# Queries of an attention stage turned by a transposing DMA, and a PSUM ring that holds scores alone

### Which function is being tuned?

```python
x = x + _L1_xattn_ref(_layernorm(x, axis=-1), ctx_2048, L1_xattn_Wq, L1_xattn_bq, L1_xattn_Wkv, L1_xattn_bkv, L1_xattn_Wp, L1_xattn_bp)

q = (x @ Wq + bq).reshape(1, B * N, H, hd)
...
q = _fq_sym(q, axis=-1)
k = _fq_sym(k, axis=-1)
v = _fq_sym(v, axis=2)
attn = jnp.einsum('bhqd,bhkd->bhqk', q, k)
attn = jax.nn.softmax(attn.astype(jnp.float32), axis=-1)
attn = _fq_unsigned(attn, axis=-1)
out = jnp.einsum('bhqk,bhkd->bhqd', attn, v)
out = jnp.transpose(out, (0, 2, 1, 3)).reshape(B, N, C)
return out @ Wp + bp
```

### What was edited?

The queries of a tile (128 rows x 16 heads x 128 repeated features, bf16) are turned by one transposing DMA that SyncE issues, from the rounded queries in SBUF straight to the tile that the scores read. SyncE issues it behind the transposing DMA of units 10 and 11 of the tile before, in the same queue. The turns on TensorE and the copies on ScalarE are gone, and the ring of three double banks holds scores only, so bank numbers follow u. The scores of a tile's first unit wait for the whole DMA.

```diff
@@ -817,14 +817,8 @@
     LAG = 10
     NU = NT * H1
     COPIES = P // N1
-    PROJECT, ADD, TURN_X, PROJECT_Q, QUANTISE, SCALE_OUT, TURN_Q, TURN_OUT = 0, 1, 4, 7, 7, 10, (11, 13), 14
+    PROJECT, ADD, TURN_X, PROJECT_Q, QUANTISE, SCALE_OUT, TURN_Q, TURN_OUT = 0, 1, 4, 7, 7, 10, 11, 14
     SCALE_Q = 2
-    products = [("q", 0), ("q", 1)]
-    for u in range(NU):
-        products.append(("s", u))
-        if u % H1 in TURN_Q and u // H1 + 1 < NT:
-            products.append(("q", 2 * (u // H1 + 1) + TURN_Q.index(u % H1)))
-    place = {p: n % NS for n, p in enumerate(products)}
     with ExitStack() as ctx:
         def sb(name, shape, dt=F32):
             return ctx.enter_context(nc.sbuf_tensor(name, shape, dt))
@@ -860,8 +854,7 @@
         s_qr = sems("a1_q_rounded")
         s_qs = sems("a1_q_scale")
         s_qi = sems("a1_q_repeated")
-        s_qT = sems("a1_qT_psum")
-        s_qT_sb = sems("a1_qT_sbuf")
+        s_qT = sems("a1_qT")
         s_s = sems("a1_scores")
         s_top = sems("a1_top")
         s_bias = sems("a1_bias")
@@ -881,11 +874,21 @@
             @block.sync
             def _(sp):
 
+                def turn_q(n):
+
+                    sp.wait_ge(s_qi, n + 1)
+                    if n >= 2:
+                        sp.wait_ge(s_s, H1 * (n - 1))
+                    sp.dma_start_transpose(qT[:, n % 2, :, :], q_int[:, n % 2, :, :, :].rearrange("p h c n -> p (h c n)")).then_inc(s_qT, 16)
+
+                turn_q(0)
                 for k in range(NU // 2):
                     sp.wait_ge(s_exp, 2 * k + 2)
                     if k >= NA:
                         sp.wait_ge(s_a, 2 * (k - NA) + 2)
                     sp.dma_start_transpose(twoT[:, k % NA, :, :], two[:, k % NA, :]).then_inc(s_twoT[k % NA], 16)
+                    if 2 * k % H1 == TURN_Q - 1 and 2 * k // H1 + 1 < NT:
+                        turn_q(2 * k // H1 + 1)
 
             @block.gpsimd
             def _(pool):
@@ -926,20 +929,15 @@
 
             @block.tensor
             def _(pe):
-                def free_banks(n):
-
-                    if n >= NS:
-                        kind, i = products[n - NS]
-                        pe.wait_ge({"q": s_qT_sb, "s": s_exp}[kind], i + 1)
-
-                def scores(n, u):
+                def scores(u):
                     h, j = u % H1, u // H1
-                    free_banks(n)
-                    if h % 8 == 0:
-                        pe.wait_ge(s_qT_sb, 2 * j + h // 8 + 1)
+                    if u >= NS:
+                        pe.wait_ge(s_exp, u - NS + 1)
+                    if h == 0:
+                        pe.wait_ge(s_qT, 16 * (j + 1))
                     for c in range(2):
                         rows = slice(c * QROWS, c * QROWS + 3 * N1)
-                        mm = nc.tensor.matmul(bank[2 * (n % NS) + c][:, :], qT[rows, j % 2, h, :],
+                        mm = nc.tensor.matmul(bank[2 * (u % NS) + c][:, :], qT[rows, j % 2, h, :],
                                               m.kT[rows, h, :], start=True, stop=True)
                     mm.then_inc(s_s, 1)
 
@@ -971,16 +969,6 @@
                         mm = nc.tensor.matmul(right, xT[:, n % 2, k, :], m.w1q[:, k, :], start=False, stop=(k == KD - 1))
                     mm.then_inc(s_q, 1)
 
-                def turn_q(n, i):
-
-                    tile, h0 = i // 2, i % 2 * 8
-                    free_banks(n)
-                    pe.wait_ge(s_qi, tile + 1)
-                    for p in range(8):
-                        mm = nc.tensor.transpose(bank[2 * (n % NS)][:, :].bitcast(BF16)[:, p * P:(p + 1) * P],
-                                                 q_int[:, tile % 2, h0 + p, :, :].rearrange("p c n -> p (c n)"), m.identb[:, :])
-                    mm.then_inc(s_qT, 1)
-
                 def turn_out(j):
 
                     pe.wait_ge(s_on, j + 1)
@@ -998,22 +986,19 @@
 
                 turn_x(0)
                 project_q(0)
-                for n, (kind, i) in enumerate(products):
-                    if kind == "q":
-                        turn_q(n, i)
-                    else:
-                        scores(n, i)
-                        if i >= LAG:
-                            values(i - LAG)
-                        j, h = i // H1, i % H1
-                        if h == TURN_X and j + 1 < NT:
-                            turn_x(j + 1)
-                        if h == PROJECT_Q and j + 1 < NT:
-                            project_q(j + 1)
-                        if h == TURN_OUT and j:
-                            turn_out(j - 1)
-                        if h == PROJECT and j > 1:
-                            project(j - 2)
+                for u in range(NU):
+                    scores(u)
+                    if u >= LAG:
+                        values(u - LAG)
+                    j, h = u // H1, u % H1
+                    if h == TURN_X and j + 1 < NT:
+                        turn_x(j + 1)
+                    if h == PROJECT_Q and j + 1 < NT:
+                        project_q(j + 1)
+                    if h == TURN_OUT and j:
+                        turn_out(j - 1)
+                    if h == PROJECT and j > 1:
+                        project(j - 2)
                 project(NT - 2)
                 for u in range(NU - LAG, NU):
                     values(u)
@@ -1026,11 +1011,6 @@
                     act.wait_ge(s_x_in, n + 1)
                     nc.scalar.copy(xT[:, n % 2, :, :].rearrange("p k n -> p (k n)"), left).then_inc(s_xT_sb, 1)
 
-                def q_copy(n):
-                    act.wait_ge(s_qT, n + 1)
-                    nc.scalar.copy(qT[:, n // 2 % 2, n % 2 * 8:n % 2 * 8 + 8, :], bank[2 * place["q", n]][:, :].bitcast(BF16)
-                                   .rearrange("p (h n) -> p h n", n=P)).then_inc(s_qT_sb, 1)
-
                 def out_copy(j):
                     act.wait_ge(s_oT, j + 1)
                     for k in range(KD):
@@ -1041,8 +1021,6 @@
                 for half in range(HALVES):
                     norms[half].scalar(nc, act, m.eps)
                 x_copy(0)
-                q_copy(0)
-                q_copy(1)
                 for u in range(NU):
                     j, h = u // H1, u % H1
                     k = u // 2
@@ -1050,14 +1028,12 @@
                     if k >= NA:
                         act.wait_ge(s_twoT[k % NA], 16 * (k // NA))
                     nc.scalar.activation(two[:, k % NA, :].bitcast(U8).rearrange("p (n two) -> p n two", two=2)[:, :, u % 2],
-                                         m.two_banks[place["s", u]][:, :], ACT.Exp, bias=bias[:, u % NB:u % NB + 1],
+                                         m.two_banks[u % NS][:, :], ACT.Exp, bias=bias[:, u % NB:u % NB + 1],
                                          scale=q_scale[:, j, h:h + 1], accum_out=den[:, j, h:h + 1]).then_inc(s_exp, 1)
                     if h == TURN_X and j + 1 < NT:
                         x_copy(j + 1)
                     if h == TURN_OUT and j:
                         out_copy(j - 1)
-                    if h in TURN_Q and j + 1 < NT:
-                        q_copy(2 * (j + 1) + TURN_Q.index(h))
                 out_copy(NT - 1)
 
             @block.vector
@@ -1084,7 +1060,7 @@
                     nc.vector.tensor_tensor(qs, q, q_inv[:, n, :].unsqueeze(2).broadcast_to([P, H1, N1]), ALU.mult).then_inc(s_qm, 1)
                     dve.wait_ge(s_qm, n + 1)
                     if n >= 2:
-                        dve.wait_ge(s_qT, 2 * (n - 1))
+                        dve.wait_ge(s_qT, 16 * (n - 1))
                     nc.vector.tensor_scalar(q_int[:, n % 2, :, 0, :], qs, ROUND, ROUND, ALU.add, ALU.subtract).then_inc(s_qr, 1)
 
                 def top_of(u):
@@ -1093,7 +1069,7 @@
                     dve.wait_ge(s_s, u + 1)
                     if h == 0:
                         dve.wait_ge(s_qs, j + 1)
-                    nc.vector.tensor_reduce(top[:, at], m.two_banks[place["s", u]][:, :], X, ALU.max, negate=True).then_inc(s_top, 1)
+                    nc.vector.tensor_reduce(top[:, at], m.two_banks[u % NS][:, :], X, ALU.max, negate=True).then_inc(s_top, 1)
                     dve.wait_ge(s_top, u + 1)
                     if u >= NB:
                         dve.wait_ge(s_exp, u - NB + 1)
```

### What did one profiled run look like?

The page is one execution under the profiler, slowest core; times in us unless marked ns, Lnnn a source line. Parts: engine busy times, 40 slices in busy tenths (PEclk is TensorE's granted clock), DMA queues, the critical chain, the costliest instruction groups (busy, mean ns, idle before and its releaser), DMA issues. The chain is left out here.

```text
span 1135.5 us, 16547 instructions
## 1 busy us (share of the span) xinstructions
PE 809.3 (71%) x6297; PEld 548.1 (48%) x6303; DVE 772.6 (68%) x1322; ACT 520.3 (46%) x762; POOL 191.8 (17%) x253
## 2 busy tenths in 40 slices
PE   6247777467777776463644399997259997899997
PEld 4136753223333333251533288886012233788886
DVE  4977656588888887386765744444947774477886
ACT  1556433387778777242421243333334554233332
POOL 1100000366666666000000400000100000000000
PEclk9567857655555555585866599999569998699999
DMA  9540000034343434000000260000460001011101
GB/s 345 128 119 1 1 2 0 1 76 75 75 75 71 70 75 85 1 1 0 1 1 0 36 76 1 1 1 1 111 113 2 3 3 44 28 47 52 42 29 38
DMA packets 106590, 51.91 MB, mean 46 GB/s; under 512 B 75537, under 2 KB 102161, under 8 KB 106513
## 3 DMA queue, kind: packets, MB, share of 16 engines
q1 hardware_dynamic: 106096, 50.73, 20.2%
q10 hardware_dynamic: 416, 0.13, 0.1%
HBM read 26.67 MB, written 7.41 MB: 30 GB/s over the span
## 5 line engine op out<-in xcount | busy, mean ns | idle before, releaser
L1052 ACT ACTIVATE a_probs_pair<-banks,a_bias,a_qscale 128x1024 uint8<-128x1024 f32 x128 | 154.5, 1209 | 44.6 <-DVE a_bias L1100 39.0
L1096 DVE TENSOR_REDUCE a_top<-banks 128x1 f32<-128x1024 f32 x128 | 155.7, 1216 | 14.7 <-PE banks L942 13.9
L921 POOL CAST a_probsT<-a_probs_pairT 128x1024 bf16<-128x1024 uint8 x128 | 130.7, 1043 | 69.2 <-DMA a_probs_pairT<-a_probs_pair 48.0
L942 PE MATMUL banks<-kT,a_qT 48*128 48x512 bf16 x256 | 77.4, 605 | 50.3 <-ACT a_probs_pair L1052 50.0
L1851 ACT ACTIVATE a_e<-banks 128x1024 f32<-128x1024 f32 x64 | 65.5, 1025 | 73.1 <-PE banks L1788 73.1
L1906 DVE TENSOR_REDUCE a_negtop<-banks 128x4 bf16<-128x1024 f32 x64 | 76.8, 1216 | 31.8 <-PE banks L1776 31.7
L953 PEld LDWEIGHTS banks<-v,a_probsT 128*128 128x128 bf16 x1024 | 37.1, 106 | 65.2 <-issue 39.9
L1633 DVE TENSOR_TENSOR f_hidden<-f_gelu,banks 128x512 f32<-128x512 f32 x32 | 22.0, 689 | 54.9 <-ACT f_gelu L1603 54.9
L953 PE MATMUL banks<-v,a_probsT 128*128 128x16 bf16 x1024 | 48.0, 177 | 12.7 <-POOL a_probsT L921 11.2
L2135 DVE SCALAR_TENSOR_TENSOR x<-banks,f_comb,x 128x256 f32<-128x256 f32 x128 | 55.6, 477 | 0.2 <-PE banks L2029 0.2
L2004 PE MATMUL banks<-f_xT_high,f_w_high 128*128 128x512 f32 x136 | 54.7, 402 | 0.4 <-ACT f_score L2051 0.4
(11 more groups left out here) (310 smaller groups left out, 1978.4 us busy)
## 6 DMA issues: line engine op xcount, KB each, us to landing
f_w_raw<-in_L_ffn_experts_gate_up SPq DMA_DIRECT2D x16, 256.0 KB, 2.7
k_parts_dram<-c_parts SPq DMA_DIRECT2D x4, 768.0 KB
a_kop<-k_parts_dram SPq DMA_DIRECT2D x2, 1536.0 KB, 19.1
w2T<-in_L_ffn_w_gating SPq DMA_DIRECT2D x2, 1024.0 KB, 11.6
f_w_raw<-in_L_ffn_experts_down SPq DMA_DIRECT2D x16, 128.0 KB, 2.7
q_parts_dram<-a_parts SPq DMA_DIRECT2D x4, 384.0 KB, 5.5
w2T<-q_parts_dram SPq DMA_DIRECT2D x2, 768.0 KB, 10.0
ctx<-in_ctx SPq DMA_DIRECT2D x1, 1024.0 KB, 6.5
```

The lines of the kernel that those rows point to most:

```text
L921: nc.gpsimd.tensor_copy(aT[:, k % NV, e_, :, :].rearrange("p c q -> p (c q)"), twoT[:, k % NA, :, :].rearrange("p c q -> p (c q)").bitcast(U8)
L942: mm = nc.tensor.matmul(bank[2 * (n % NS) + c][:, :], qT[rows, j % 2, h, :], m.kT[rows, h, :], start=True, stop=True)
L1052: nc.scalar.activation(two[:, k % NA, :].bitcast(U8).rearrange("p (n two) -> p n two", two=2)[:, :, u % 2], m.two_banks[place["s", u]][:, ...
L1096: nc.vector.tensor_reduce(top[:, at], m.two_banks[place["s", u]][:, :], X, ALU.max, negate=True).then_inc(s_top, 1)
```

### How long did it take before?

| what | before |
| --- | --- |
| time, median of 3 runs | 1143.18 us (1142.56 to 1143.77) |
| the profiled execution: time, span | 1137.29 us, 1135.5 us |
| VectorE busy, whole span | 772.6 us (68%) |
| TensorE busy, whole span | 809.3 us (71%) |
| ScalarE busy, whole span | 520.3 us (46%) |
| GpSimd busy, whole span | 191.8 us (17%) |
| row maxima of the scores (L1096, VectorE), 128 | 155.7 us, 1216 ns each |
| exponentials (L1052, ScalarE), 128 | 154.5 us, 1209 ns each |
| scores (L942, TensorE), 256 | 77.4 us, 605 ns each |

### What happened to the run time?

Run time went up by 0.54%.

The kernel after takes 1148.86 us (median of 20 runs) against 1142.74 us before (20 runs), a ratio of 1.0054 with a 95% interval of 1.0042 to 1.0066: 6.1 us slower.

The account below looks back on a forecast made before the run. VectorE's row maxima, one every 1.40 us, were taken to set the pace in attention 1. A loss of 8 us over seven tiles plus 2.7 us at the head gave about 11 us more: 1154 us, range 1146 to 1162 us.

Parts of the forecast that it names:

- What the change saves: Attention 1, VectorE: two gaps of about 0.7 us go from each of seven tiles, 1.4 us a tile, 10 us.
- When the queries land: Transfer of a tile's queries, twice a pair's bytes: 3.2 to 6.4 us until it lands, likely 4.8 us.
- What a tile loses: First scores of each tile: 2.5 us wait (1 to 4), unhidden, against 1.4 us saved; loss about 1.1 us.
- The head: Start of attention 1, where nothing overlaps the transfer: first row maximum starts 2.7 us later.
- The sum: Whole kernel: +8 us over seven tiles and +2.7 us at the head, about 11 us more, 1154 us.
- The other side: Queries' transfer costs no more than a pair's 3.2 us: kernel ends at about 1141 us; chance of faster 0.12.

### Why was the prediction right in its direction, and where its sizes were off?

The main cause of the 6.1 us: the transposing DMA of a tile's queries lands 4.4 us after its issue, and it is issued so late that the tile's first scores wait for it. The first row maximum of the third tile starts 3.82 us after the one before instead of 1.38 us. The same landing time costs 2.2 us once more at the head of the stage, where nothing overlaps it. With the same transfer issued two units earlier, and nothing else changed, the kernel took 1136.67 us, 0.9941 (0.9922 to 0.9960) of the kernel before, and attention 1 took 234.4 us instead of 249.0 us. With the transfers of tiles 1 to 7 left out (all scores then read the queries of tile 0) attention 1 took 233.8 us, hardly less, so it is the time of landing that costs and not the load on the DMA engines.

**What the change saves.** The prediction took 1.4 us a tile for the two gaps on VectorE behind TensorE's turns. Right: with neither turns nor transfers in the tiles, a tile took 27.81 us against 29.32 us before, 1.5 us less, 10.5 us over seven tiles. In the kernel before, the scores behind a turn start when an exponential has freed their bank, and the row maximum follows them:

```profile
270.51 0.61 PE L942 MATMUL banks<-kT,a_qT 48*128 48x512 bf16 x2 [0.54 <-ACT a_probs_pair L1052]
...
271.15 1.23 DVE L1096 TENSOR_REDUCE a_top<-banks 128x1 f32<-128x1024 f32 x1 [0.65 <-PE banks L942]
```

By these rows it is the turn's place in the ring that cost the time, and not the 17 us of work on TensorE and 14.4 us on ScalarE that the stage has lost. No run took the turns out and kept their places, so this part is argued from the rows and not shown by a run.

**When the queries land.** The prediction bounded the transfer by 3.2 us, the time of a pair of exponentials with half the bytes, and twice that, and took 4.8 us as likely. It was 4.4 us, and cut in halves 3.3 us for the first. The bounds were sound; the middle was 0.4 us too long. By the straight line through the two sizes 2.2 us of the time do not grow with the bytes.

**What a tile loses.** This step missed. The prediction had each tile wait 2.5 us, and none of it hidden under the output projection, against 1.4 us saved: a net loss of 1.1 us. The wait at the first scores was 2.44 us in the third tile (3.82 less 1.38). That it met the forecast is in part luck: the queries landed 0.4 us sooner after their issue than forecast, but the issue started 0.1 us later than forecast, the first maximum started 0.8 us after the landing and not 0.65 us, and it was due 0.1 us earlier than forecast (all counted from the maximum of unit 11 of the tile before, which started at 276.36). What failed is the claim that nothing of the wait is hidden: the projection had a wait of its own. The same place of the kernel before:

```profile
277.44 1.22 DVE L1096 TENSOR_REDUCE a_top<-banks 128x1 f32<-128x1024 f32 x1
...
278.04 2.08 PE L996 MATMUL banks<-w1p,a_outT 128*128 128x256 f32 x4 [0.82 <-ACT a_outT L1037]
...
280.15 0.42 DVE L1116 TENSOR_TENSOR x<-x,banks 128x256 f32<-128x256 f32 x1 [1.25 <-PE banks L996]
...
280.69 1.23 DVE L1096 TENSOR_REDUCE a_top<-banks 128x1 f32<-128x1024 f32 x1
```

There the projection waits for its input from ScalarE and starts 0.60 us after the maximum of the tile's first unit; VectorE's add behind it holds the next maximum, which starts 3.25 us after the first. After the change the late scores give ScalarE the time to be ready, the projection starts 0.14 us after the maximum, and the next maximum comes 2.77 us after it (2.76 us in most tiles, against 3.26 us). The late scores and the projection's wait for ScalarE run at the same time, so 0.5 us of the wait is hidden. A tile therefore loses 2.44 - 0.50 = 1.94 us and saves 1.5 us: 0.45 us net, not 1.1 us. Two boundaries between tiles are worse. At the first there is no projection to share the wait with (from unit 7 of the first tile to that of the second 27.91 us against 26.81 us, 1.1 us net). At the last the queries landed after 5.3 us and not 4.4 us, and the first maximum started 4.74 us after the one before, 0.9 us more than in the others.

**The head.** The prediction had 2.7 us; it was 2.2 us (5.08 against 2.85 us), smaller by the shorter landing. With tile 0 alone turned by TensorE again, the head took 2.84 us and the kernel 1146.55 us.

**The sum.** 2.2 us at the head, 1.1 us at the first boundary, six times 0.46 us and 0.9 us at the last make 7.0 us, which is the stage's growth from 242.0 to 249.0 us. The prediction's 11 us was too large chiefly by the tiles (8 us against 4.8 us). Of these 4.8 us, 0.9 us is the late landing at the last tile, for which the prediction had no term, and which by chance makes up for part of what it took too high in the others.

**The other side.** The prediction's way to a faster kernel was a transfer as short as a pair's. With the transfer cut in two halves the first landed in 3.3 us, and the kernel took 1139.01 us, 0.9971 (0.9955 to 0.9987) of before. What made the change slower is when the transfer is issued, and not the turn by DMA as such; only the 2.2 us at the head stay when it is issued two units earlier (5.10 us against 2.85 us before).

### What carries over to other kernels?

Before a transfer takes over work from an engine, count the time from its issue to the first reader, in units of the pace-setting engine, and set it against the time to landing of a transfer already in the trace; issue it that many units earlier, or cut it so that the first reader needs a small first piece. Where the work taken away lies on an engine that does not set the pace, look for the buffers and places it held: here, by the rows, the PSUM ring gave the 1.5 us a tile. Where two waits end near each other, the second absorbs part of the first: take the lengths between two fixed points of the steady loop, and not the sum of idle times.

### What did the runs show of the hardware?

With the transfers issued two units earlier, the eight transposing DMAs of 2048 columns kept SyncE's queue issuing for 1.69 to 3.50 us each, and landed 4.3 to 6.1 us after the start of the issue; that of tile 0, with no other transfer near it, took 1.81 us and landed after 4.4 us. A long issue and a late landing are two things: the one with the shortest issue, 1.69 us, landed last, after 6.1 us, and one with 2.32 us of issue landed after 4.4 us. In the kernel after, too, an issue of 3.16 us landed after 4.6 us and one of 3.19 us after 5.3 us. It was not tried what delays a landing.
